# Expert stage of a vision-transformer kernel: units of 256 rows instead of 512

## The chip, the cores and the metric

The kernel runs on one core of a Trainium2 chip. Its engines are TensorE (PE; PEld is its weight load), VectorE (DVE), ScalarE (ACT), GpSimd (POOL) and SyncE (SP, which here only issues transfers), each with its own instruction queue that runs in order; semaphores tie them together. The metric is the device time of one execution in microseconds (us), lower is better.

## The reference

One transformer layer over 8 images of 1024 tokens with 256 channels: patches are embedded, an attention block is added, and then a mixture of experts. Only the last is touched by the change. Each of the 8192 tokens goes to its two best of eight experts; an expert is a layer of 256 to 512 with Gelu and one of 512 to 256.

```python
logits = jnp.einsum('bsd,de->bse', xn, Wr) + br
top_vals, top_idx = jax.lax.top_k(logits, K)          # K = 2 of E = 8
w = jax.nn.softmax(top_vals, axis=-1)
w_full = jnp.einsum('bsk,bske->bse', w, jax.nn.one_hot(top_idx, E, dtype=w.dtype))
y = jnp.zeros(x.shape[:-1] + (DOUT,), x.dtype)
for e in range(E):
    h = jax.nn.gelu(jnp.einsum('bsd,dh->bsh', xn, W1[e]) + b1[e], approximate=False)
    y_e = jnp.einsum('bsh,hd->bsd', h, W2[e]) + b2[e]
    y = y + y_e * w_full[..., e, None]
```

## The kernel before

The program runs four stages one after the other: `embed_and_project`, `orthonormal_operands`, `attention` and `experts`. At the end of attention every token is normalised, routed, and written twice (once for each of its experts) as a row of 260 numbers into a DRAM buffer `sorted_d`, which has a region for each expert. A row holds the 256 channels, the token's number, its experts and the ratio of its two weights.

The stage `experts` walks through these regions in units of 512 rows (`TB` = 4 tiles of 128). The number of units is fixed, 16,384 / 512 + 7 = 39, since each of the eight regions may end in a unit that is not full. Which expert and which rows a unit has is worked out on VectorE at the stage's start (`tab`, `tab_row`); regions are filled up with rows of padding (`pad_region`, nine stores), whose token number is out of range, so that the scatter leaves them out. Units beyond the last full one run on padding alone.

A unit u goes through these steps:

- SyncE loads the first-layer weights (`first_layer`, L1596), the rows (`rows_of`, L1587) and the second-layer weights with their bias (`second_layer`, L1606 and L1608), in this order, each into one of two buffers. Weights are held as a high and a low half-precision part, 512 KB for each layer. The load of the second layer waits until VectorE has taken the last output of unit u - 2, and the first-layer load of the next unit is queued behind it.
- TensorE transposes the rows (`x_of`, L1803), ScalarE applies scale and shift (`xf`, L1654) and casts the high part (`x_hi`, L1657), VectorE makes the low part (`low_part`, L1749).
- TensorE runs the first layer (`hidden`, L1815): for each of four blocks of 128 hidden numbers six products, whose moving side is the whole unit. ScalarE computes Gelu twice for each block (L1667 in single, L1671 in half precision), VectorE the low part (`low`, L1754).
- VectorE reads token numbers and weights out of the rows (`tails`, eight short operations, L1734 to L1745).
- TensorE runs the second layer (`outputs`, L1830): for each of the unit's tiles of 128 rows twelve products of 256 columns. VectorE adds the bias (L1765) and multiplies by the row's weight (L1770) into one of two sets of result buffers `y`.
- GpSimd adds each tile's 128 result rows to the output in DRAM with a scatter that accumulates (L1636). A token occurs in two experts, and an accumulating scatter must not meet another one of the same row, so GpSimd waits before a unit's first scatter until all scatters of the unit before have landed (`summed`).

The order on each engine is written out by hand. TensorE runs first layer u, transposes u + 1, second layer u - 1. VectorE runs, for each unit, the low part of Gelu, the tails of the next unit, and the outputs of the unit before, with the low part of the next unit's x among them. ScalarE runs Gelu of unit u and then the x of unit u + 1.

Of the kernel before, what the change touches and what calls it, by code (L numbers as in the profile page):

```python
# [678 lines left out]
def attention(nc, a, dr, hs, late, out):  # L679


    with ExitStack() as ctx:
        m = Maker(nc, ctx, "p3")
        NB = B * NT
        RS = N * B + 512
        WR = C + 4
# [805 lines left out]
def experts(nc, a, dr, late, out):  # L1492


    with ExitStack() as ctx:
        m = Maker(nc, ctx, "p4")
        TB = 4
        HT = F // P
        RS = N * B + 512
        WR = C + 4  # L1500
        NU = 2 * N * B // 512 + E - 1
        W1 = CK * F
        U32 = mybir.dt.uint32
        ident, norm, order, steps, below, counts = (late[n] for n in ("ident", "norm", "order", "steps", "below", "counts"))
        over = m.sb("over", [P, E, 16])
        units = m.sb("units", [P, E])
# [21 lines left out]
        gate = m.sb("gate", [P, 4, TB])  # L1528
        xf = m.sb("xf", [P, CK, 512])
        x_hi = m.sb("x_hi", [P, CK, 512], F16)  # L1530
        x_lo = m.sb("x_lo", [P, CK, 512], F16)
        g32 = m.sb("g32", [P, HT, 512])
        g_hi = m.sb("g_hi", [P, 2, HT, 512], F16)
        g_lo = m.sb("g_lo", [P, 2, HT, 512], F16)
        biased = m.sb("biased", [P, 2, C])
# [34 lines left out]
        def pad_region(eng, e):  # L1570

            row = eng.value_load(tab_row[0:1, 2 * P + e:2 * P + e + 1], min_val=0, max_val=E * RS - 512)  # L1572
            eng.dma_start(sorted_d[ds(row, 512)].rearrange("(t p) c -> p t c", p=P), pad[:]).then_inc(padded.sem, 16)

        @block.sync
        def _(sp):
            sp.wait_ge(pool_set.sem, 4)
            sp.dma_start(sorted_d[E * RS:E * RS + 512].rearrange("(t p) c -> p t c", p=P), pad[:]).then_inc(padded.sem, 16)
            sp.wait_ge(tab_in.sem, 2)
            def rows_of(u):  # L1580
                k = u % 2
                if u >= 2:

                    sp.wait_ge(ut_mm.sem, ut_mm.done(2 * (u - 2) + 1))
                    sp.wait_ge(tail_done.sem, tail_done.done(u - 2))
                row = sp.value_load(tab_row[0:1, P + u:P + u + 1], min_val=0, max_val=E * RS)
                sp.dma_start(rows[:, k], sorted_d[ds(row, 512)].rearrange("(t p) c -> p t c", p=P)).then_inc(row_in[k].sem, 16)  # L1587

            def first_layer(u):
                k = u % 2  # L1590
                e = sp.value_load(tab_row[0:1, u:u + 1], min_val=0, max_val=E - 1)
                if u >= 2:

                    sp.wait_ge(h_mm.sem, h_mm.done(4 * (u - 2) + 3))
                    sp.wait_ge(gh_done.sem, gh_done.done(4 * (u - 2) + 3))
                sp.dma_start(wt[:, k, :, 0:W1], weights_d[ds(e, 1), :, :, 0:W1].rearrange("o p k n -> (o p) k n")).then_inc(w1_in[k].sem, 16)  # L1596
                sp.dma_start(b1[:, k], a["b1"][ds(e, 1)].rearrange("o p n -> (o p) n")).then_inc(w1_in[k].sem, 16)
                return e

            def second_layer(u, e):  # L1600
                k = u % 2
                if u >= 2:

                    sp.wait_ge(y_mm.sem, y_mm.done(4 * (u - 2) + 3))
                    sp.wait_ge(biased_done.sem, biased_done.done(4 * (u - 2) + 3))
                sp.dma_start(wt[:, k, :, W1:2 * W1], weights_d[ds(e, 1), :, :, W1:2 * W1].rearrange("o p k n -> (o p) k n")  # L1606
                             ).then_inc(w2_in[k].sem, 16)
                sp.dma_start(b2[:, k], a["b2"][ds(e, 1)].rearrange("o p n -> (o p) n")).then_inc(w2_in[k].sem, 16)  # L1608

            e0 = first_layer(0)  # L1610
            for e in range(3):
                pad_region(sp, e)
            sp.wait_ge(padded.sem, padded.done(0))
            rows_of(0)
            second_layer(0, e0)
            rows_of(1)
            for u in range(1, NU):
                e = first_layer(u)
                if u + 1 < NU:
                    rows_of(u + 1)  # L1620
                second_layer(u, e)

        @block.gpsimd
        def _(pool):
            nc.gpsimd.memset(pad[:], 0.0).then_inc(pool_set.sem, 1)
            pool.wait_ge(pool_set.sem, 1)
            for c, by in ((C, float(1 << 20)), (C + 1, -1.0), (C + 2, -1.0)):
                nc.gpsimd.memset(pad[:, :, c:c + 1], by).then_inc(pool_set.sem, 1)
            flat = out.rearrange("t p c -> (t p) c")
            for u in range(NU):  # L1630
                if u:

                    pool.wait_ge(summed.sem, summed.done(u - 1))
                for t in range(TB):
                    pool.wait_ge(y_done.sem, y_done.done(4 * u + t))
                    nc.gpsimd.indirect_dma_start(flat[:, :], bass.IndirectOffsetOnAxis(ap=back[:, u % 4, t:t + 1], axis=0), y[u % 2][t][:], None,  # L1636
                                                 bounds_check=N * B - 1, oob_is_err=False, compute_op=ALU.add).then_inc(summed.sem, 16)
            pool.wait_ge(summed.sem, summed.done(NU - 1))

        @block.scalar  # L1640
        def _(act):
# [5 lines left out]
            def x_parts(u):  # L1647

                for c, ps in enumerate((ps_x, ps_r)):
                    act.wait_ge(ut_mm.sem, ut_mm.done(2 * u + c))  # L1650
                    if u and c == 0:

                        act.wait_ge(x_lo_done.sem, x_lo_done.done(u - 1))
                    nc.scalar.activation(xf[:, c, :], ps[:], ACT.Identity, bias=norm[:, 1, c:c + 1],  # L1654
                                         scale=norm[:, 0, c:c + 1]).then_inc(xf_done.sem, 1)
                act.wait_ge(xf_done.sem, xf_done.done(2 * u + 1))
                nc.scalar.copy(x_hi[:], xf[:]).then_inc(x_hi_done.sem, 1)  # L1657

            def hidden(u):

                act.wait_ge(w1_in[u % 2].sem, w1_in[u % 2].done(u // 2))
                for t in range(HT):
                    n = 4 * u + t
                    act.wait_ge(h_mm.sem, h_mm.done(n))
                    if u:
                        act.wait_ge(gl_done.sem, gl_done.done(n - 4))
                    nc.scalar.activation(g32[:, t, :], ps_h[t][:], ACT.Gelu, bias=b1[:, u % 2, t:t + 1])  # L1667
                    if u >= 2 and t == 0:

                        act.wait_ge(y_mm.sem, y_mm.done(4 * (u - 2) + 3))  # L1670
                    nc.scalar.activation(g_hi[:, u % 2, t, :], ps_h[t][:], ACT.Gelu, bias=b1[:, u % 2, t:t + 1]  # L1671
                                         ).then_inc(gh_done.sem, 1)
# [8 lines left out]
        def _(dve):  # L1681
# [16 lines left out]
            def step_of(name, ins):  # L1698
# [4 lines left out]

            link(nc.vector.tensor_tensor(over[:], counts[:].unsqueeze(2).broadcast_to([P, E, 16]),
                                         steps[:].unsqueeze(1).broadcast_to([P, E, 16]), ALU.is_gt))
            link(nc.vector.tensor_reduce(units[:], over[:], AX_X, ALU.add))
# [6 lines left out]
            link(nc.vector.tensor_tensor(small[:, 2:3], order[:, 1, 0:1], small[:, 1:2], ALU.subtract))  # L1713
            link(nc.vector.tensor_scalar(small[:, 3:4], small[:, 2:3], 512.0, None, ALU.mult))
            link(nc.vector.tensor_scalar(small[:, 4:5], small[:, 0:1], float(RS), small[:, 3:4], ALU.mult, ALU.add))
# [40 lines left out]
            def outputs(u, t):  # L1756
                if t == 0:
                    dve.wait_ge(tail_done.sem, tail_done.done(u))
                    dve.wait_ge(w2_in[u % 2].sem, w2_in[u % 2].done(u // 2))
                n = 4 * u + t  # L1760
                dve.wait_ge(y_mm.sem, y_mm.done(n))
# [13 lines left out]
            for u in range(NU + 1):  # L1775
# [4 lines left out]
                for t in range(TB):  # L1780
                    if u:
                        outputs(u - 1, t)
                    if t == 1 and u + 1 < NU:
                        low_part(u + 1)

        @block.tensor
        def _(pe):
# [18 lines left out]
            def hidden(u):  # L1806
                pe.wait_ge(w1_in[u % 2].sem, w1_in[u % 2].done(u // 2))
                pe.wait_ge(x_lo_done.sem, x_lo_done.done(u))
                for t in range(HT):
# [3 lines left out]
                    for c in range(CK):  # L1813
                        for wp, x in ((0, x_hi), (0, x_lo), (1, x_hi)):
                            last = pe.matmul(ps_h[t][:], wt[:, u % 2, wp, c * F + t * P:c * F + (t + 1) * P], x[:, c, :], start=(n == 0),  # L1815
                                             stop=(n == 3 * CK - 1))
                            n += 1
                    last.then_inc(h_mm.sem, 1)

            def outputs(u):  # L1820
                pe.wait_ge(w2_in[u % 2].sem, w2_in[u % 2].done(u // 2))
                pe.wait_ge(gl_done.sem, gl_done.done(4 * u + 3))
                for t in range(TB):
                    n = 4 * u + t
                    if n >= 2:
# [19 lines left out]
def program(nc, a, out):  # L1845
    with ExitStack() as ctx:
        m = Maker(nc, ctx, "all")
        hs = m.sb("h", [P, TILES, C])
        late = {"counts": m.sb("counts", [P, E]), "ident": m.sb("ident", [P, P]), "norm": m.sb("norm", [P, 2, CK]),
                "order": m.sb("order", [P, 2, P]), "steps": m.sb("steps", [P, 16]), "below": m.sb("below", [P, E, E])}  # L1850

# [8 lines left out]
        parts_d = dram("parts_d", [B, 2 * HD, 2, 2, 2, 4, N], F16)  # L1860
        sorted_d = dram("sorted_d", [E * (N * B + 512) + 512, C + 4])
        weights_d = dram("weights_d", [E, P, 2, 8, C], F16)
# [76 lines left out]
```

## Time and profile before

| | |
|---|---|
| median of 3 runs | 4709.1 us (4708.78 to 4710.11) |
| profiled execution, own time | 4708.81 us |
| its span in the trace | 4707.0 us |
| TensorE busy over the span | 4232.9 us, 90% |
| VectorE, ScalarE, GpSimd busy | 76%, 68%, 63% |
| granted TensorE clock, mean | 0.956 |
| first scatter to the output | at 4247.6 us |

Times in the trace count from the span's start. The shares are averages over stages with different limits: the attention takes the span from about 600 to 4190 us, the expert stage the last 520 us. What a change in the expert stage is worth is to be read from rows of that stage.

### The profile page before, as it was taken

To read this page: it belongs to the slowest core of one execution; us is meant where nothing else is said; L and a number is where in the kernel's file an instruction comes from. 1 tells how busy PE (TensorE), PEld (TensorE's weight loads), DVE (VectorE), ACT (ScalarE), POOL (GpSimd) and SP (SyncE) were. 2 spreads that over 40 slices of the span, in tenths; PEclk is the share of its full clock that TensorE was granted. 3 is DMA by queue.
4 is the path that set the end of the run, shared out by engine and by line. 5 is a ranking of instruction groups with operands and counts; after the bars stand their busy time and mean duration, and the time that the engine had idled before them with its cause. 6 is when DMAs were issued, how large, how long until landed. Compare 5 with 4: busy or idle time off the path is not lost. (4 is left out here: it accounts for less than half of the span.)

```text
span 4707.0 us, 159912 instructions
## 1 busy us (share of the span) xinstructions
PE 4232.9 (90%) x62981; PEld 2674.2 (57%) x62981; DVE 3573.2 (76%) x7409; ACT 3182.3 (68%) x5119; POOL 2945.7 (63%) x1966
## 2 busy tenths in 40 slices
PE   7861389999999999999999999999999999959997
PEld 4530156656665666566656656665666566636665
DVE  6668378878887888788878878887888788846665
ACT  1210278777787787778778777777887777736664
POOL 1124067767776777677767767776777677725555
PEclk9985699999999999999999999999999999979999
DMA  3350810010001000100010010001000100027884
GB/s 110 117 148 22 245 40 17 17 37 22 20 16 42 17 16 18 42 16 18 18 42 16 17 34 27 16 16 42 20 16 17 42 16 18 16 90 173 196 197 112
DMA packets 331949, 249.35 MB, mean 53 GB/s; under 512 B 180103, under 2 KB 292664, under 8 KB 326600
## 3 DMA queue, kind: packets, MB, share of 16 engines
q1 hardware_dynamic: 299816, 210.12, 16.6%
q0 software_dynamic: 28608, 33.86, 3.8%
q10 hardware_dynamic: 3424, 4.07, 0.3%
q8 instruction: 57, 0.93, 0.1%
q14 instruction: 44, 0.36, 0.0%
HBM read 140.63 MB, written 102.57 MB: 52 GB/s over the span
## 5 line engine op out<-in xcount | busy, mean ns | idle before, releaser
L936 POOL TENSOR_TENSOR p_s_l<-p_dd,p_s_h 128x1024 f16<-128x1024 f32 x512 | 1101.2, 2151 | 778.0 <-DVE p_s_h L1141 776.7
L1056 ACT ACTIVATE p_p<-p_ps_a,p_st 128x512 f32<-128x512 f32 x1024 | 705.6, 689 | 722.9 <-DVE p_st L1150 679.2
L938 POOL TENSOR_TENSOR p_s_l<-p_gg,p_s_h 128x1024 f16<-128x1024 f32 x512 | 1100.8, 2150 | 63.5 <-ACT p_gg L1028 63.5
L1360 PE MATMUL p_ps_d<-p_keys,p_q_bd 128*32 128x512 f16 x12288 | 786.0, 390 | 46.6 <-DMA p_keys<-parts_d 29.5
L1360 PE MATMUL p_ps_g<-p_keys,p_q_bd 128*32 128x512 f16 x12288 | 759.9, 382 | 23.2 <-DMA p_keys<-parts_d 22.8
L1145 DVE TENSOR_REDUCE p_mx<-p_ps_a 128x1 f32<-128x512 f32 x1024 | 698.4, 682 | 99.1 <-PE p_ps_a L1381 99.1
L1193 DVE COPY p_pt<-p_ps_t 128x1024 f32<-128x1024 f32 x512 | 622.1, 1215 | 27.8 <-PE p_ps_t L1401 27.8
L1134 DVE TENSOR_TENSOR p_s_l<-p_ps_d,p_s_h 128x1024 f16<-128x1024 f32 x512 | 623.2, 1217 | 21.9 <-ACT p_s_h L1020 14.7
L1381 PE MATMUL p_ps_a<-p_s_h,p_mix_h 64*64 64x512 f16 x6144 | 611.1, 386 | 13.6 <-issue 13.5
L1381 PE MATMUL p_ps_a<-p_s_h,p_mix_l 64*64 64x512 f16 x6144 | 599.8, 378 | 0.0
L1360 PEld LDWEIGHTS p_ps_g<-p_keys,p_q_bd 128*32 128x32 f16 x12288 | 451.2, 137 | 244.9 <-DMA p_keys<-parts_d 28.8
L1141 DVE CAST p_s_h<-p_dd 128x1024 f16<-128x1024 f32 x512 | 368.5, 720 | 266.0 <-ACT p_dd L1016 258.3
L1360 PEld LDWEIGHTS p_ps_d<-p_keys,p_q_bd 128*32 128x32 f16 x12288 | 408.3, 140 | 279.6 <-issue 98.8
L1401 PE MATMUL p_ps_t<-p_ident,p_p 128*128 128x128 f32 x4096 | 560.1, 280 | 2.1 <-DVE p_pt L1193 2.1
L1401 PEld LDWEIGHTS p_ps_t<-p_ident,p_p 128*128 128x128 f32 x4096 | 438.8, 141 | 212.7 <-issue 210.4
L1016 ACT ACTIVATE p_dd<-p_ps_d 128x1024 f32<-128x1024 f32 x512 | 520.8, 1017 | 55.3 <-PE p_ps_d L1360 54.5
L1024 ACT ACTIVATE p_s_h<-p_ps_g 128x1024 f16<-128x1024 f32 x512 | 535.3, 1045 | 27.2 <-PE p_ps_g L1360 27.2
L1028 ACT ACTIVATE p_gg<-p_ps_g 128x1024 f32<-128x1024 f32 x512 | 536.1, 1047 | 0.0
L1020 ACT CAST p_s_h<-p_ps_d 128x1024 f16<-128x1024 f32 x512 | 517.5, 1011 | 0.0
L1381 PE MATMUL p_ps_a<-p_s_l,p_mix_h 64*64 64x512 f16 x6144 | 421.0, 377 | 1.0 <-issue 1.0
L1636 POOL DMA_INDIRECT out<-p_y,p_back x156 | 255.4, 1637 | 256.2 <-DMA out<-p_y,p_back 126.2
L1381 PEld LDWEIGHTS p_ps_a<-p_s_h,p_mix_h 64*64 64x64 f16 x6144 | 182.7, 106 | 246.8 <-issue 147.9
(215 smaller groups left out, 5819.6 us busy)
## 6 DMA issues: line engine op xcount, KB each, us to landing
p_wt<-weights_d SPq DMA_DIRECT2D x78, 512.0 KB, 3.9
p_rows<-sorted_d SPq DMA_DIRECT2D x39, 520.0 KB, 6.6
qr_qt<-parts_d SPq DMA_DIRECT2D x32, 512.0 KB, 8.6
p_q_bd<-parts_d SPq DMA_DIRECT2D x512, 32.0 KB, 2.2
p_keys<-parts_d SPq DMA_DIRECT2D x128, 128.0 KB, 3.4
all_h<-p_hc SPq DMA_DIRECT2D x64, 128.0 KB, 2.2
v_d<-p_vs SPq DMA_DIRECT2D x64, 128.0 KB, 2.0
parts_d<-p_qt_hi SPq DMA_DIRECT2D x32, 256.0 KB, 3.2
```

The lines of the kernel that those rows point to most:

```text
L936: nc.gpsimd.tensor_tensor(s_l[:, k, 1], dd[:], s_h[:, k, 1], ALU.subtract).then_inc(rl_done.sem, 1)
L938: nc.gpsimd.tensor_tensor(s_l[:, k, 2], gg[:], s_h[:, k, 2], ALU.subtract).then_inc(gl_done.sem, 1)
L1016: nc.scalar.activation(dd[:], ps_d[:], ACT.Square, scale=DX).then_inc(dd_done.sem, 1)
L1024: nc.scalar.activation(s_h[:, k, 2], ps_g[:], ACT.Square, scale=GX)
L1028: nc.scalar.activation(gg[:], ps_g[:], ACT.Square, scale=GX).then_inc(gg_done.sem, 1)
L1056: nc.scalar.activation(p[:, g % 2, x], ps_a[:, x], ACT.Exp, scale=1 / MX, bias=st[:, 0, g, x:x + 1], accum_out=st[:, 1, g, x:x + 1]).then_ ...
L1134: nc.vector.tensor_tensor(s_l[:, k, 0], ps_d[:], s_h[:, k, 0], ALU.subtract).then_inc(dl_done.sem, 1)
L1145: nc.vector.tensor_reduce(mx[:, g % 2, x:x + 1], ps_a[:, x], AX_X, ALU.max).then_inc(mx_done.sem, 1)
L1193: nc.vector.tensor_copy(pt[:].rearrange("p t m o (g x n) -> p g x (t m o) n", x=2, n=OC)[:, g], ps_t[:].rearrange("p (x t) (m n) -> p x (t ...
L1360: last_mm = pe.matmul(ps[c * 32:(c + 1) * 32, mh], q_bd[:, g // 4, kind * 4 + qp * 2 + hq].rearrange("p h m -> p (h m)")[:, 2 * (g % 4) + ...
L1381: last_mm = pe.matmul(ps_a[mh * 64:(mh + 1) * 64, x], w[x * 64:(x + 1) * 64, kind], f[x * 64:(x + 1) * 64, k, kind, mh], start=(n == 0), s ...
L1401: last_mm = pe.transpose(ps_t[:, t, :], p[:, g % 2, t // 4, t % 4 * P:(t % 4 + 1) * P], ident[:])
```

## The change

A unit has 256 rows in place of 512 (`TB` = 2), and there are 16,384 / 256 + 7 = 71 units in place of 39. Blocks of x, of the hidden numbers and of padding are half as wide, the table of thresholds that counts an expert's units has 32 steps in place of 16, and the counts of the semaphores follow. VectorE's low part of the next x stands behind the first of two output tiles, where it stood behind the second of four. Weight loads, biases, the number of rows in one scatter, and the order of the steps on the engines stay. The core of the diff (the other lines put `UR` or `TB` where 512 or 4 stood):

```diff
-        TB = 4
+        TB = 2
+        UR = TB * P
         HT = F // P
-        RS = N * B + 512
+        RS = N * B + UR
         WR = C + 4
-        NU = 2 * N * B // 512 + E - 1
+        NU = 2 * N * B // UR + E - 1
...
-        over = m.sb("over", [P, E, 16])
+        over = m.sb("over", [P, E, 32])
...
-        xf = m.sb("xf", [P, CK, 512])
-        x_hi = m.sb("x_hi", [P, CK, 512], F16)
-        x_lo = m.sb("x_lo", [P, CK, 512], F16)
-        g32 = m.sb("g32", [P, HT, 512])
+        xf = m.sb("xf", [P, CK, UR])
+        x_hi = m.sb("x_hi", [P, CK, UR], F16)
+        x_lo = m.sb("x_lo", [P, CK, UR], F16)
+        g32 = m.sb("g32", [P, HT, UR])
...
-                sp.dma_start(rows[:, k], sorted_d[ds(row, 512)].rearrange("(t p) c -> p t c", p=P)).then_inc(row_in[k].sem, 16)
+                sp.dma_start(rows[:, k], sorted_d[ds(row, UR)].rearrange("(t p) c -> p t c", p=P)).then_inc(row_in[k].sem, 16)
...
-                    sp.wait_ge(y_mm.sem, y_mm.done(4 * (u - 2) + 3))
-                    sp.wait_ge(biased_done.sem, biased_done.done(4 * (u - 2) + 3))
+                    sp.wait_ge(y_mm.sem, y_mm.done(TB * (u - 2) + TB - 1))
+                    sp.wait_ge(biased_done.sem, biased_done.done(TB * (u - 2) + TB - 1))
...
                 for t in range(TB):
-                    pool.wait_ge(y_done.sem, y_done.done(4 * u + t))
+                    pool.wait_ge(y_done.sem, y_done.done(TB * u + t))
                     nc.gpsimd.indirect_dma_start(flat[:, :], bass.IndirectOffsetOnAxis(ap=back[:, u % 4, t:t + 1], axis=0), y[u % 2][t][:], None,
...
                 for t in range(TB):
                     if u:
                         outputs(u - 1, t)
-                    if t == 1 and u + 1 < NU:
+                    if t == 0 and u + 1 < NU:
                         low_part(u + 1)
...
-                            last = pe.matmul(ps_h[t][:], wt[:, u % 2, wp, c * F + t * P:c * F + (t + 1) * P], x[:, c, :], start=(n == 0),
+                            last = pe.matmul(ps_h[t][:, 0:UR], wt[:, u % 2, wp, c * F + t * P:c * F + (t + 1) * P], x[:, c, :], start=(n == 0),
```

On GpSimd, this is where the scatters of the stage begin (`p_pad` is the block of padding, `p_y` the results, `p_back` the token numbers; behind each row stand the semaphores that it waits for). Before:

```order
L1625 MEMSET p_pad 128x1040
L1628 MEMSET p_pad 128x4 [waits p4_pool_set]
L1628 MEMSET p_pad 128x4 x2
L1636 DMA out<-p_y,p_back 8192x256 [waits p4_y_done] x4
L1636 DMA out<-p_y,p_back 8192x256 [waits p4_y_done,p4_summed]
L1636 DMA out<-p_y,p_back 8192x256 [waits p4_y_done] x3
```

The same place now:

```order
L1626 MEMSET p_pad 128x520
L1629 MEMSET p_pad 128x2 [waits p4_pool_set]
L1629 MEMSET p_pad 128x2 x2
L1637 DMA out<-p_y,p_back 8192x256 [waits p4_y_done] x2
L1637 DMA out<-p_y,p_back 8192x256 [waits p4_y_done,p4_summed]
L1637 DMA out<-p_y,p_back 8192x256 [waits p4_y_done]
```

The wait for the scatters of the unit before (`p4_summed`) stood before every fourth scatter and now stands before every second one.

On VectorE, one unit's outputs and what follows them, in the middle of the stage. Before:

```order
L1765 TENSOR_TENSOR p_biased<-p_ps_y,p_b 128x256 [waits p4_y_mm,p4_y_done,p4_w2_in1,p4_tail_done]
L1770 TENSOR_SCALAR p_y<-p_biased,p_gate 128x256 [waits p4_summed,p4_biased_done]
L1765 TENSOR_TENSOR p_biased<-p_ps_y,p_b 128x256 [waits p4_y_done,p4_y_mm]
L1770 TENSOR_SCALAR p_y<-p_biased,p_gate 128x256 [waits p4_biased_done]
L1749 TENSOR_TENSOR p_x_lo<-p_xf,p_x_hi 128x1024 [waits p4_x_hi_done]
L1765 TENSOR_TENSOR p_biased<-p_ps_y,p_b 128x256 [waits p4_y_done,p4_y_mm]
L1770 TENSOR_SCALAR p_y<-p_biased,p_gate 128x256 [waits p4_biased_done]
L1765 TENSOR_TENSOR p_biased<-p_ps_y,p_b 128x256 [waits p4_y_done,p4_y_mm]
L1770 TENSOR_SCALAR p_y<-p_biased,p_gate 128x256 [waits p4_biased_done]
L1754 TENSOR_TENSOR p_g_lo<-p_g,p_g_hi 128x512 [waits p4_gh_done] x4
```

The same place now:

```order
L1766 TENSOR_TENSOR p_biased<-p_ps_y,p_b 128x256 [waits p4_y_mm,p4_y_done,p4_w2_in0,p4_tail_done]
L1771 TENSOR_SCALAR p_y<-p_biased,p_gate 128x256 [waits p4_summed,p4_biased_done]
L1750 TENSOR_TENSOR p_x_lo<-p_xf,p_x_hi 128x512 [waits p4_x_hi_done]
L1766 TENSOR_TENSOR p_biased<-p_ps_y,p_b 128x256 [waits p4_y_done,p4_y_mm]
L1771 TENSOR_SCALAR p_y<-p_biased,p_gate 128x256 [waits p4_biased_done]
L1755 TENSOR_TENSOR p_g_lo<-p_g,p_g_hi 128x256 [waits p4_gh_done] x4
```

The low part of the next x (`p_x_lo`) has one output tile ahead of it where it had two, and is half as wide, as is the low part of Gelu (`p_g_lo`); the output operations themselves are as wide as before.

## Rows read from the trace of the kernel before

**Rows 1.** Windows of 100 us, whole core: busy us (instructions) by engine; clock, DMA.
```profile
core 0: us, PE busy (x) PEld busy (x) DVE busy (x) ACT busy (x) POOL busy (x), PEclk, DMA share, GB/s
...
4400.00:4500.00 100.00, 100.00 (x711) 69.77 (x709) 67.70 (x188) 65.71 (x98) 57.84 (x36) 1.00 0.82 198
```

**Rows 2.** Chain that ended last, one unit: start us, us, engine, line.
```profile
4306.12 5.18 PE p_ps_h L1815 x24
4311.30 0.44 PE p_ps_x L1803 x4
...
4312.17 5.34 PE p_ps_y L1830 x48
```

**Rows 3.** Timeline of GpSimd, one unit: start us, us, instruction [idle before, releaser].
```profile
4445.18 1.55 POOL L1636 DMA_INDIRECT out<-p_y,p_back  x1 [4.39 <-DMA out<-p_y,p_back]
4447.04 1.97 POOL L1636 DMA_INDIRECT out<-p_y,p_back  x1 [0.30 <-issue]
...
4451.17 1.55 POOL L1636 DMA_INDIRECT out<-p_y,p_back  x1 [0.30 <-issue]
```

**Rows 4.** Chain that ended last, two landings of a unit's last scatter.
```profile
4622.93 7.36 DMA out<-p_y,p_back
...
4691.55 2.73 DMA out<-p_y,p_back
```

**Rows 5.** Timeline of GpSimd, first scatter of the first and last unit.
```profile
4247.61 2.52 POOL L1636 DMA_INDIRECT out<-p_y,p_back  x1 [57.09 <-DVE p_y L1770]
...
4695.05 1.55 POOL L1636 DMA_INDIRECT out<-p_y,p_back  x1 [1.95 <-DMA out<-p_y,p_back]
```

**Rows 6.** Chain that ended last, start of the stage: padding, first first layer.
```profile
4204.21 9.56 DMA sorted_d<-p_pad
...
4223.48 6.62 PE p_ps_h L1815 x24
```

**Rows 7.** Windows of 4 us, whole core, late in the stage; columns as in rows 1.
```profile
4628.00:4632.00 4.00, 0.76 (x8) 0.45 (x6) 1.54 (x10) 0.82 (x1) 0.94 (x1) 1.00 0.64 183
4632.00:4636.00 4.00, 4.00 (x23) 2.94 (x22) 2.85 (x6) 0.00 (x0) 3.39 (x3) 0.57 0.30 33
...
4692.00:4696.00 4.00, 0.00 (x0) 0.00 (x0) 0.00 (x0) 0.00 (x0) 2.05 (x2) 0.50 0.02 0
```

**Rows 8.** Transfers: what, queue, count, KB of each, median us to landing.
```profile
p_wt<-weights_d SPq DMA_DIRECT2D x78, 512.0 KB, 3.9
p_rows<-sorted_d SPq DMA_DIRECT2D x39, 520.0 KB, 6.6
...
p_b<-in_b SPq DMA_DIRECT2D x39, 128.0 KB, 3.9
...
out<-p_y,p_back POOLq DMA_INDIRECT x156, 5.5
```

**Rows 9.** Timeline of TensorE, ScalarE and VectorE in one unit.
```profile
4442.80 0.38 PE L1815 MATMUL p_ps_h<-p_x_hi,p_wt 128*128 128x512 f16 x1
...
4444.35 0.69 ACT L1667 ACTIVATE p_g<-p_ps_h,p_b 128x512 f32<-128x512 f32 x1 [3.86 <-PE p_ps_h L1815]
4444.94 0.68 ACT L1671 ACTIVATE p_g_hi<-p_ps_h,p_b 128x512 f16<-128x512 f32 x1
...
4449.48 0.69 DVE L1754 TENSOR_TENSOR p_g_lo<-p_g,p_g_hi 128x512 f16<-128x512 f32 x1 [0.60 <-ACT p_g_hi L1671]
...
4450.82 1.04 ACT L1657 CAST p_x_hi<-p_xf 128x1024 f16<-128x1024 f32 x1
...
4451.06 0.42 DVE L1765 TENSOR_TENSOR p_biased<-p_ps_y,p_b 128x256 f32<-128x256 f32 x1
...
4452.52 1.22 DVE L1749 TENSOR_TENSOR p_x_lo<-p_xf,p_x_hi 128x1024 f16<-128x1024 f32 x1
```

**Rows 10.** Timeline of SyncE's queue, one unit's two weight loads.
```profile
4443.64 0.58 SPq L1606 DMA_DIRECT2D p_wt<-weights_d  x1
...
4445.70 0.58 SPq L1596 DMA_DIRECT2D p_wt<-weights_d  x1
```

More of the change, by code:

```diff
@@ L684, in attention @@
         NB = B * NT
-        RS = N * B + 512
+        RS = N * B + 256
         WR = C + 4
@@ L1496, in experts @@
         m = Maker(nc, ctx, "p4")
-        TB = 4
+        TB = 2
+        UR = TB * P
         HT = F // P
-        RS = N * B + 512
+        RS = N * B + UR
         WR = C + 4
-        NU = 2 * N * B // 512 + E - 1
+        NU = 2 * N * B // UR + E - 1
         W1 = CK * F
@@ L1528, in experts @@
         gate = m.sb("gate", [P, 4, TB])
-        xf = m.sb("xf", [P, CK, 512])
-        x_hi = m.sb("x_hi", [P, CK, 512], F16)
-        x_lo = m.sb("x_lo", [P, CK, 512], F16)
-        g32 = m.sb("g32", [P, HT, 512])
-        g_hi = m.sb("g_hi", [P, 2, HT, 512], F16)
-        g_lo = m.sb("g_lo", [P, 2, HT, 512], F16)
+        xf = m.sb("xf", [P, CK, UR])
+        x_hi = m.sb("x_hi", [P, CK, UR], F16)
+        x_lo = m.sb("x_lo", [P, CK, UR], F16)
+        g32 = m.sb("g32", [P, HT, UR])
+        g_hi = m.sb("g_hi", [P, 2, HT, UR], F16)
+        g_lo = m.sb("g_lo", [P, 2, HT, UR], F16)
         biased = m.sb("biased", [P, 2, C])
@@ L1570, in pad_region @@
         def pad_region(eng, e):
-            row = eng.value_load(tab_row[0:1, 2 * P + e:2 * P + e + 1], min_val=0, max_val=E * RS - 512)
-            eng.dma_start(sorted_d[ds(row, 512)].rearrange("(t p) c -> p t c", p=P), pad[:]).then_inc(padded.sem, 16)
+            row = eng.value_load(tab_row[0:1, 2 * P + e:2 * P + e + 1], min_val=0, max_val=E * RS - UR)
+            eng.dma_start(sorted_d[ds(row, UR)].rearrange("(t p) c -> p t c", p=P), pad[:]).then_inc(padded.sem, 16)
         @block.sync
@@ L1577, in _ @@
             sp.wait_ge(pool_set.sem, 4)
-            sp.dma_start(sorted_d[E * RS:E * RS + 512].rearrange("(t p) c -> p t c", p=P), pad[:]).then_inc(padded.sem, 16)
+            sp.dma_start(sorted_d[E * RS:E * RS + UR].rearrange("(t p) c -> p t c", p=P), pad[:]).then_inc(padded.sem, 16)
             sp.wait_ge(tab_in.sem, 2)
@@ L1653, in x_parts @@
                         act.wait_ge(x_lo_done.sem, x_lo_done.done(u - 1))
-                    nc.scalar.activation(xf[:, c, :], ps[:], ACT.Identity, bias=norm[:, 1, c:c + 1],
+                    nc.scalar.activation(xf[:, c, :], ps[:, 0:UR], ACT.Identity, bias=norm[:, 1, c:c + 1],
                                          scale=norm[:, 0, c:c + 1]).then_inc(xf_done.sem, 1)
@@ L1666, in hidden @@
                         act.wait_ge(gl_done.sem, gl_done.done(n - 4))
-                    nc.scalar.activation(g32[:, t, :], ps_h[t][:], ACT.Gelu, bias=b1[:, u % 2, t:t + 1])
+                    nc.scalar.activation(g32[:, t, :], ps_h[t][:, 0:UR], ACT.Gelu, bias=b1[:, u % 2, t:t + 1])
                     if u >= 2 and t == 0:
-                        act.wait_ge(y_mm.sem, y_mm.done(4 * (u - 2) + 3))
-                    nc.scalar.activation(g_hi[:, u % 2, t, :], ps_h[t][:], ACT.Gelu, bias=b1[:, u % 2, t:t + 1]
+                        act.wait_ge(y_mm.sem, y_mm.done(TB * (u - 2) + TB - 1))
+                    nc.scalar.activation(g_hi[:, u % 2, t, :], ps_h[t][:, 0:UR], ACT.Gelu, bias=b1[:, u % 2, t:t + 1]
                                          ).then_inc(gh_done.sem, 1)
@@ L1702, in step_of @@
                 ins.then_inc(step_done.sem, 1)
-            link(nc.vector.tensor_tensor(over[:], counts[:].unsqueeze(2).broadcast_to([P, E, 16]),
-                                         steps[:].unsqueeze(1).broadcast_to([P, E, 16]), ALU.is_gt))
+            link(nc.vector.tensor_tensor(over[:], counts[:].unsqueeze(2).broadcast_to([P, E, 32]),
+                                         steps[:].unsqueeze(1).broadcast_to([P, E, 32]), ALU.is_gt))
             link(nc.vector.tensor_reduce(units[:], over[:], AX_X, ALU.add))
@@ L1713, in _ @@
             link(nc.vector.tensor_tensor(small[:, 2:3], order[:, 1, 0:1], small[:, 1:2], ALU.subtract))
-            link(nc.vector.tensor_scalar(small[:, 3:4], small[:, 2:3], 512.0, None, ALU.mult))
+            link(nc.vector.tensor_scalar(small[:, 3:4], small[:, 2:3], float(UR), None, ALU.mult))
             link(nc.vector.tensor_scalar(small[:, 4:5], small[:, 0:1], float(RS), small[:, 3:4], ALU.mult, ALU.add))
@@ L1759, in outputs @@
                     dve.wait_ge(w2_in[u % 2].sem, w2_in[u % 2].done(u // 2))
-                n = 4 * u + t
+                n = TB * u + t
                 dve.wait_ge(y_mm.sem, y_mm.done(n))
@@ L1823, in outputs @@
                 for t in range(TB):
-                    n = 4 * u + t
+                    n = TB * u + t
                     if n >= 2:
@@ L1849, in program @@
         late = {"counts": m.sb("counts", [P, E]), "ident": m.sb("ident", [P, P]), "norm": m.sb("norm", [P, 2, CK]),
-                "order": m.sb("order", [P, 2, P]), "steps": m.sb("steps", [P, 16]), "below": m.sb("below", [P, E, E])}
+                "order": m.sb("order", [P, 2, P]), "steps": m.sb("steps", [P, 32]), "below": m.sb("below", [P, E, E])}
         def dram(name, shape, dt=F32):
@@ L1860, in program @@
         parts_d = dram("parts_d", [B, 2 * HD, 2, 2, 2, 4, N], F16)
-        sorted_d = dram("sorted_d", [E * (N * B + 512) + 512, C + 4])
+        sorted_d = dram("sorted_d", [E * (N * B + 256) + 256, C + 4])
         weights_d = dram("weights_d", [E, P, 2, 8, C], F16)
@@ L1923 @@
         "order": np.stack([np.triu(np.ones((P, P), np.float32), 1), rows(np.zeros(P, np.float32)) + np.arange(P, dtype=np.float32).reshape(P, 1)], axis=1),
-        "steps": rows(np.arange(16, dtype=np.float32) * 512),
+        "steps": rows(np.arange(32, dtype=np.float32) * 256),
         "below": np.broadcast_to(np.tril(np.ones((E, E), np.float32)), (P, E, E)),
```

## Prediction

> **What bounds the kernel now.** Only the stage after the attention is touched, so I cut the span there first. In the windows of that stage [rows 1] TensorE is busy for all of 4400 to 4500 at a granted clock of 1.00, and the DMA engines stand at 0.82. The chain of waits for one unit [rows 2] then shows what fills TensorE: the first layer takes 5.18 us (24 products of 512 columns), the transposes 0.44 us on each of two banks (the twin row is the same), the second layer 5.34 us (48 products of 256 columns). That is 11.4 us a unit, and in the middle of the stage units do follow each other at that distance. So far TensorE is the bound.
>
> The next look is at who is nearly late, because a unit of half the size halves TensorE's work and not everybody's. GpSimd adds each unit to the output in four scatters, and before the first one of a unit it waits until all four of the unit before have landed. Its timeline [rows 3] shows scatters 1.86 us apart within a unit (4445.18 to 4447.04), and 4.39 us of idle time before the first, ended by the landing. In the chain [rows 4] the last scatter of a unit landed 7.36 us after its start at 4622.93, late in the stage, and 2.73 us after it at 4691.55, when nothing else moved any more. The next unit's first scatter starts at 4695.05 [rows 5], 0.77 us after that landing. So GpSimd's round of a unit is 3 x 1.86 + L + 0.77 = 6.35 us + L, where L is the landing of its last scatter. With L = 5.0 that is 11.4 us, as long as TensorE's round. With 7.36 it is 13.7 us: there the scatters are the bound already. From the first scatter at 4247.61 [rows 5] to the first of unit 39 at 4695.05 are 38 steps of 11.77 us on average: TensorE's 11.4 us with a few units of 13 to 15 us in it.
>
> **What the change removes.** 71 units of 256 rows are 18,176 rows against 39 x 512 = 19,968, so 9% fewer rows are padded through all steps. A unit's work on TensorE goes by columns: 24 products of 256 columns at the second layer's own price, 5.34 / 48 = 0.111 us, are 2.67 us; half of the transposes 0.44 us; 24 products of the second layer 2.67 us. Together 5.78 us. 71 such rounds would be 410 us against 39 x 11.4 = 445 us, a gain of 34 us if TensorE stayed the bound.
>
> The start gets shorter, since the first scatter of all waits for a pipeline that fills with half-size units. Nine blocks of padding are stored before the first rows are read, and the wait for the last of these stores is 9.56 us [rows 6]: half the bytes, so some 5 us less. Two first layers are run through on the way (6.62 us and one like it): 6.6 us less. The transposes, Gelu and casts of units 0 and 1 are half as wide too, and the same rows show those steps as a chain of pieces of about 1 us: I take another 6 us. That is 18 us, bounds 10 and 22. At the end two scatters fewer follow the first of the last unit, 3.7 us less.
>
> **What it adds, and where.** Three loops go round once a unit, whatever its size.
>
> First, GpSimd. A unit has two scatters of 128 rows each, as large as before, so the number of scatters falls only from 156 to 142, but the waits for a landing rise from 38 to 70. The round is 1.86 + L + 0.77 = 2.63 us + L. What is queued behind that wait on GpSimd is only the next scatter; VectorE waits for it two units later before it may overwrite a result buffer, and everything else follows VectorE. L is the term that decides. Its bounds are rows: 2.73 us with nothing else moving (though the window around it shows 0 GB/s [rows 7], so that scatter had hardly a row to write) and 7.36 us. The median of all 156 scatters is 5.5 us [rows 8]. I take 5.5, because the traffic that surrounds it stays about the same, as follows.
>
> Second, the DMA traffic. Each unit loads its expert's weights whole, twice 512 KB and 130 KB of biases, however few rows it has; the rows shrink from 520 to 260 KB [rows 8] and the scattered rows from 512 to 256 KB. So a unit moves 1.67 MB instead of 2.19 MB, and the stage 119 MB instead of 85 MB. At 2.19 MB in 11.4 us the engines were 0.82 busy [rows 1]; in proportion, 1.67 MB keeps them 0.82 x 11.4 x 1.67 / 2.19 = 7.1 us busy. At a round of 8.1 us that is 0.88, a little more than now, which is why I take the median of all scatters and not the lower landing that makes today's round fit 11.4 us. In a round of 5.78 us the transfers would not fit at all.
>
> Third, VectorE with ScalarE and TensorE. VectorE makes the low half of x for the next unit behind the outputs of the unit before (the operation at 4452.52 [rows 9]), TensorE's first layer waits for it, ScalarE's Gelu for that, VectorE's low half of Gelu for that, and then come the tails, the outputs and the next low half of x, in this order in one queue. For the new size: low half of x of 512 columns, priced as the Gelu low half, 0.69 us, and 0.1 us to TensorE. The first Gelu began 1.55 us after its first layer did (TensorE 4442.80, ScalarE 4444.35 [rows 9]), of which six products of 5.18 / 24 us are 1.30 us, so now 0.25 + 6 x 0.111 = 0.91 us. Eight activations follow, of 512 columns 0.69 us each and 0.59 us apart; the cast of 1024 columns takes 1.04 us, so 256 columns take 0.50 us and come 0.41 us apart: the last ends 3.4 us after the first began. Then 0.42 us for the last low half (256 columns, the price of the output addition at 4451.06), 0.89 us for the tails (4450.17 to 4451.06, eight operations on a few numbers that get no shorter) and half of the 1.46 us from the first output to the cast. Sum 0.79 + 0.91 + 3.4 + 0.05 + 0.42 + 0.89 + 0.73 = 7.2 us. The same loop in the kernel before hides within TensorE's 11.4 us; now it is longer than TensorE's 5.78 us.
>
> The weight loads form no loop of their own above these. SyncE issues the second layer's load when VectorE has taken the last output of two units before, the first layer's load 2.06 us later (4443.64 and 4445.70 [rows 10]), and its landing takes 3.9 us [rows 8]: some 6 us after that output, against a round of 7.2 us or more. It would be late from a landing of about 5 us; I cost it at nothing and keep it as a risk upwards.
>
> **The sum.** A run is the first scatter, the rounds, the end and what lies around the span. Before: 4247.6 + 38 x 11.77 + 12.0 (4695.05 to the span's end at 4707.0) + 1.8 = 4708.8 us, the profiled execution's own time, 0.3 us from the median of 4709.1. After: (4247.6 - 18) + 70 P + (12.0 - 3.7) + 1.8 = 4239.7 + 70 P. The longest of the loops gives P: the scatters' 2.63 + 5.5 = 8.13 us against 7.2, 7.1 and 5.78. So 4239.7 + 569 = 4809 us. Each 0.1 us in P is 7 us. The change breaks even at P = 6.70 us, that is at L = 4.07 us, provided that VectorE's loop were shorter than that as well.
>
> **The rivals.** (a) Landings fall to 4.6 us or less, because two scatters are in flight instead of three; then VectorE's loop is the bound at 7.2 us: 4744 us, and up to P = 7.6, 4772 us. For it: in the middle of the stage the last landing was already about 5.0. Against: the DMA engines get fuller.
>
> (b) Landings of 6.5 to 7.4 us. Where the scatters were the bound before, between 4577 and 4643, the last scatter of a unit was issued 2 us behind the weight loads and landed after 6.2 to 7.4 us, the 7.36 of [rows 4] among them. In the new kernel VectorE waits for the scatters in every unit, so loads and scatters keep that phase. P = 9.1 to 10.0, 4880 to 4940 us. Against: then the engines have pauses again.
>
> (c) TensorE's clock. With TensorE idle 2 to 3 us in each round, it might be granted the lower level, as in 4632 to 4636, which shows 0.57 after a stretch with 0.76 us of work in 4 [rows 7]. At 1.2 instead of 2.4 GHz the first layer takes 2.67 us longer, and VectorE's loop 9.9 us: 4930 us. Against: the pauses here are shorter than that one.
>
> (d) The other side: TensorE stays the bound at 5.78 us, 4239.7 + 405 = 4644 us, faster by 65 us. The mechanism is a landing that doesn't grow with the load, 3.1 us at most, with VectorE's loop priced 1.4 us too long. By the 2.73 us of [rows 4] the scatters' round is 5.36 us, which would allow it; the median of 5.5 and the 0.82 of the DMA engines speak against it.
>
> The Trainium skill, in "DMA: Bandwidth & Descriptors", section "Anatomy of one DMA — SWDGE (gpsimd) path", prices a transfer of this path at a constant 2.0 us plus its bytes at 436 GB/s, which for 128 rows of 1 KB would be 2.3 us, and with it case (d). The trace does not agree where it matters: 2.73 us is close, 5.5 us in the median is not. The section "Issuing engines are not separate DMA queues" of the same page says that transfers of all issuing engines interleave on the same 16 DMA engines, which is the side that the 5.5 us take.
>
> **How the numbers follow.** The forecast, P from 7.6 to 9.1 (landing 5.0 to 6.5): 57%. (a) 21%, (b) 12%, (c) 5%, (d) 5%. The time is that of the forecast at the median landing, 4809 us. The range runs from VectorE's loop, 4744 us, to the middle of (b), P = 9.65, 4915 us; out of it are (c), (d), half of (b) and a little of (a) below 7.2. A measurement here can tell 0.2%, 9.4 us, from no change: only P from 6.57 to 6.83 would be that, between (a) and (d), 2% taken from these two. Faster 4%, same 2%, slower 94%.
>
> **What the profile would show.** Right: 71 units about 8 us apart; GpSimd's idle time before every first scatter ended by the landing, with about L - 1.55 + 0.77 us; scatters landing after 5 to 6 us; TensorE with pauses of 2 us or more in front of the first layer, released by the low half of x, at a clock of 1.00; DMA share 0.85 or more; the first scatter near 4230. If VectorE is found waiting for ScalarE and no longer for landings, and rounds are 7.2 us, it is (a). Rounds of 9 us or more with a clock of 1.00 are (b), with a clock well under 1.00 (c). TensorE without pauses would make the prediction wrong altogether.

## The result, and the profile after

The changed kernel takes 4825.2 us in the median (4821.4 to 4835.6, 4 runs) against 4709.6 us, a ratio of 1.0249 with a 95% interval of 1.0231 to 1.0267. It is 116 us slower; 4809 was predicted, with a range of 4744 to 4915. In two of the experiments below one execution each ran far longer at a low granted clock (5618 us at 0.736 with half of the weights, 19,117 us at 0.209 with three edits together), and the medians leave these two out.

In the profiled execution (4824.09 us, span 4821.2) the first scatter stands at 4234.51 and that of the last unit at 4814.11, 70 rounds of 8.28 us. The sum of the prediction with measured terms: 4234.5 + 70 x 8.28 + 7.1 to the end of the span + 2.9 around it = 4824.1 us. Predicted were 4229.6 + 70 x 8.13 + 8.3 + 1.8.

Windows of the stage, columns as in [rows 1]:

```profile
core 0: us, PE busy (x) PEld busy (x) DVE busy (x) ACT busy (x) POOL busy (x), PEclk, DMA share, GB/s
...
4300.00:4400.00 100.00, 78.04 (x682) 66.97 (x680) 60.22 (x222) 59.94 (x145) 41.28 (x26) 0.98 0.88 221
4400.00:4500.00 100.00, 76.81 (x590) 62.65 (x588) 53.45 (x200) 52.95 (x124) 36.12 (x24) 0.88 0.81 198
```

TensorE, busy for all of such a window before, is now busy for 77 to 78 us of 100, and its granted clock is below 1.00. The DMA engines move slightly more than before, 198 to 221 GB/s against 198.

The timeline of GpSimd, three units, beside [rows 3]:

```profile
4517.75 1.55 POOL L1637 DMA_INDIRECT out<-p_y,p_back  x1 [4.15 <-DVE p_y L1771]
4519.61 1.55 POOL L1637 DMA_INDIRECT out<-p_y,p_back  x1 [0.30 <-issue]
4526.44 1.55 POOL L1637 DMA_INDIRECT out<-p_y,p_back  x1 [5.28 <-DMA out<-p_y,p_back]
4528.30 1.55 POOL L1637 DMA_INDIRECT out<-p_y,p_back  x1 [0.30 <-issue]
4535.53 1.62 POOL L1637 DMA_INDIRECT out<-p_y,p_back  x1 [5.68 <-DMA out<-p_y,p_back]
```

Two scatters, a wait of 5 us, two scatters: GpSimd stands still for longer than it works, as the new order of its queue says. The landing of the last one can be read in the chain that ended last, beside [rows 4], and from 4400 to 4600 two thirds of the chain are such landings:

```profile
4519.61 6.06 DMA out<-p_y,p_back
...
4528.30 6.46 DMA out<-p_y,p_back
```

4528.30 + 6.46 + 0.77 is 4535.53, the start of the next unit's first scatter: the round of 2.63 us plus the landing. The landings on this stretch of the chain run from 3.7 to 7.3 us; the two shown are longer than the average. From 4600 to 4700 the chain runs over the weight loads too: 37% of it are landings of scatters, 15% the bias load `b1`, 12% the first layer.

The waits of the whole stage show this second thing, which the prediction had at nothing (engine, line, waited for: us in all, times, longest):

```profile
POOL out L1637 <- DMA out<-p_y,p_back: 281.8, 59, 6.5
...
PE p_ps_h L1816 <- DMA p_b<-in_b: 107.0, 49, 4.2
...
PE p_ps_h L1816 <- issue: 24.8, 21, 4.4
...
DVE p_back L1735 <- DMA out<-p_y,p_back: 12.3, 7, 3.3
...
PE p_ps_h L1816 <- DVE p_x_lo L1750: 2.1, 1, 2.1
```

49 waits of TensorE at a first layer are put down to its bias (`b1`, the load of 2 KB issued right behind the first-layer weights). The semaphore that it waits for there (`w1_in`) counts the 512 KB of weights and the 2 KB together; TensorE's products use the weights only, the bias is for ScalarE. No run counts the two apart, so what the bias alone costs is not shown. Only one wait is put down to the low half of x, but there are more of these: of the 21 pauses under `issue`, for which the profile names no releaser, the one that ends at 4429.14 ends 0.10 us after VectorE has made the low half of x (4428.36, 0.68 us). Which of the two waits is the bound, the scatters' or the load's, the profile alone doesn't say: 281.8 and 107.0 us may be one cause and its echo, or two bounds of like size. The experiments ask that.

The transfers, beside [rows 8]:

```profile
p_wt<-weights_d SPq DMA_DIRECT2D x142, 512.0 KB, 4.0
p_rows<-sorted_d SPq DMA_DIRECT2D x71, 260.0 KB, 4.7
...
p_b<-in_b SPq DMA_DIRECT2D x71, 128.0 KB, 4.3
```

and the 142 scatters landed after 5.5 us in the median, as before.

### The profile page after: what moved, and what is told of

Same layout as the page of the kernel before. It is cut to its first block and busy times, and to the rows that moved or that the text cites. A ratio compares the mean times of both kernels' runs of the same rounds, so it can differ in the third digit from the quotient of the medians.

```text
span 4821.2 us, 162906 instructions
## 1 busy us (share of the span) xinstructions
PE 4240.0 (88%) x63553; PEld 2743.9 (57%) x63553; DVE 3602.6 (75%) x7797; ACT 3222.4 (67%) x5471; POOL 2914.5 (60%) x1952
## 5 line engine op out<-in xcount | busy, mean ns | idle before, releaser
L1637 POOL DMA_INDIRECT out<-p_y,p_back x142 | 225.1, 1585 | 400.8 <-DMA out<-p_y,p_back 281.8
L1816 PE MATMUL p_ps_h<-p_x_hi,p_wt 128*128 128x256 f16 x1136 | 238.5, 307 | 134.0 <-DMA p_b<-in_b 107.0
```

## Experiments

Each was timed beside the kernel before on its chip (4712 us in the median of these). Theory 1 is the prediction's, the scatters' round; theory 2 puts the weight loads in its place; theory 3 VectorE's loop.

**The wait alone, in the kernel before.** One more wait, every byte as it was:

```diff
                 for t in range(TB):
+                    if t == 2:
+                        pool.wait_ge(summed.sem, 16 * (4 * u + 2))
                     pool.wait_ge(y_done.sem, y_done.done(4 * u + t))
```

> The kernel before (512 rows, 39 units), with one wait added: GpSimd also waits for the landing of a unit's first two scatters before its third. As many waits for a landing as 78 half-size units would have, with all transfers and all other work as before. Theory 1: a unit's round is 2 x (2.63 + L), at L = 5.5 us 16.3 us, so 38 x (16.3 - 11.8) = 170 us more, about 4880 us; at L = 4.5 us 14.3 us and about 4805. Theory 2: nothing changes, 4709 us, since no byte is added.

Measured: 4883.2 us, ratio 1.0368 (1.0350 to 1.0385), 171 us more. The scatters' round is a real price: twice 2.63 us plus a landing in each unit. First scatters at 4248.19 and 4866.20 make rounds of 16.26 us, so a landing takes the 5.5 us that were put in, on average. Nothing of the weights was changed for it. So far theory 1.

**The wait loosened, in the changed kernel.** Odd units scatter into a second buffer with a semaphore of its own, and VectorE's waits for landings follow. The sum of the two buffers is left out.

```diff
-            flat = out.rearrange("t p c -> (t p) c")
+            flat = [out.rearrange("t p c -> (t p) c"), dr["out2"]]
...
-                if u:
-                    pool.wait_ge(summed.sem, summed.done(u - 1))
+                if u >= 2:
+                    pool.wait_ge(summed[u % 2].sem, summed[u % 2].done(u // 2 - 1))
...
-                    nc.gpsimd.indirect_dma_start(flat[:, :], ...
+                    nc.gpsimd.indirect_dma_start(flat[u % 2][:, :], ...
```

> The changed kernel (256 rows), but units with an odd number scatter into a second buffer, so that a unit's first scatter waits for the landing of two units before and not of the one before. The final sum of the two buffers is left out. Bytes, loads and numbers of scatters stay. Theory 1 (the scatters' round of 2.63 us plus landing is the bound): the round falls to the next loop, VectorE's 7.2 us or a late weight load, so 4740 to 4775 us against 4825. Theory 2 (the weight loads, that is bytes and their landing, are the bound: TensorE waits 107 us for them): nothing changes, 4810 to 4830 us.

Measured: 4838.6 us, ratio 1.0271 (1.0254 to 1.0288). Theory 1 alone is refuted: GpSimd stands in no wait for a landing any more, and the time is no shorter. The chain that ended last shows what has taken its place. One stretch of it, from VectorE's last output of a unit to the same two units later (SPq is SyncE's issuing):

```profile
4441.53 0.34 DVE p_biased L1767
...
4442.07 0.56 SPq L1607
...
4444.08 0.56 SPq L1597
...
4444.83 5.87 DMA p_b<-in_b
...
4450.74 3.77 PE p_ps_h L1817 x18
...
4458.85 0.34 DVE p_biased L1767
```

The output releases the second-layer load; the first-layer load is issued 2 us later and `b1` behind it; `b1`, the last of a queue of 1.15 MB, lands 5.87 us after its issue; only then does the first layer of the next unit begin. Its Gelu, the tails and the outputs of the unit before follow it in VectorE's order, and these outputs release the next load but one. The way round is 4458.85 - 4441.53 = 17.3 us for two units, 8.66 a unit. The rounds limp: the SyncE timeline of this run has second-layer loads at 4442.07, 4448.85, 4459.39 and 4466.17, so 6.8 and 10.5 us in turn. In the long ones TensorE's pause costs it its clock:

```profile
4448.00:4449.00 1.00, 0.00 (x0) 0.00 (x0) 0.96 (x3) 0.00 (x0) 0.46 (x1) 1.00 1.09 223
4449.00:4450.00 1.00, 0.00 (x0) 0.00 (x0) 0.03 (x1) 0.00 (x0) 1.00 (x1) 1.00 0.71 209
4450.00:4451.00 1.00, 0.26 (x2) 0.20 (x3) 0.00 (x0) 0.00 (x0) 0.70 (x2) 0.84 0.66 157
4451.00:4452.00 1.00, 1.00 (x7) 0.69 (x6) 0.00 (x0) 0.00 (x0) 0.95 (x1) 0.50 0.88 256
```

After this pause of 3.27 us (TensorE's timeline has it end at 4450.74) the granted clock stands at 0.50, the 1.2 GHz level, and the first layer begins on it (6 to 7 products a us in place of 11 to 12). This is a part of the way round: 18 products take 3.77 us in the chain, where at 0.111 us each they would take 2.0, so about 1.8 of the 17.3 us are the clock's.

**The load loosened, in the changed kernel.** Rows and first-layer weights of unit u + 1 ahead of the second-layer weights of unit u:

```diff
+            e = first_layer(1)
             for u in range(1, NU):
-                e = first_layer(u)
+                e_next = e
                 if u + 1 < NU:
                     rows_of(u + 1)
+                    e_next = first_layer(u + 1)
                 second_layer(u, e)
+                e = e_next
```

> The changed kernel with all its work, but SyncE issues the rows and the first-layer weights of unit u + 1 ahead of the second-layer weights of unit u, so that the first-layer load no longer stands behind the wait for the outputs of unit u - 2. Theory A (two loops of about 8.2 us each, the scatters' round and the weight loads' two-unit loop; each holds the time up alone): TensorE's wait for the loads (107 us) goes, the time does not, 4800 to 4825 us. Theory B (the late weight loads are the bound and the scatters only follow): 7.2 us a round, 4745 to 4765 us.

Measured: 4857.7 us, ratio 1.0314 (1.0297 to 1.0332), 32 us slower than the changed kernel. Theory 2 alone falls too: TensorE's wait for `b1` is gone from the waits, and no time with it. Its pauses stand under `issue` now, and each of the 71 first layers starts 0.10 us after the low half of x, which in VectorE's queue stands behind waits for the scatters. The scatters hold it up, and more than before:

```profile
POOL out L1640 <- DMA out<-p_y,p_back: 348.7, 65, 6.6
...
PE p_ps_h L1819 <- issue: 144.4, 69, 4.1
DVE p_back L1738 <- DMA out<-p_y,p_back: 81.6, 53, 3.1
```

First scatters at 4231.20 and 4847.22 make rounds of 8.80 us, so some 6.2 us from a last scatter's start to its landing. The expectation's 4800 to 4825 took the landing as it was.

**Both loosened, no byte taken away.** The two edits above together:

> Both loops loosened with no byte taken away: odd units scatter into a second buffer (the final sum of the two buffers is left out) and the first-layer weights are issued ahead. Theory A: the next loop is VectorE's, 7.2 us, beside 7.1 us of transfers, so 4740 to 4775 us. Theory C (the DMA engines are full at 8.2 us a round, and neither wait mattered): 4810 us or more.

Measured: 4710.4 us, ratio 0.9996 (0.9987 to 1.0006), so 115 us less than the changed kernel, where each edit alone made it slower (by 13 and 32 us), and less than the 4740 to 4775 expected. Theory A is shown: there are two loops of 8.3 to 8.8 us, and each alone holds the time. The DMA engines were never the bound at 8.2 us; they move 253 GB/s here at a share of 0.94:

```profile
4400.00:4500.00 100.00, 85.83 (x767) 74.24 (x765) 67.99 (x253) 66.52 (x162) 46.11 (x30) 1.00 0.94 253
```

The rounds are regular, 6.73 us (first scatters at 4226.77 and 4697.87), below the 7.2 that I had put on VectorE's loop, and TensorE pauses 0.94 us before each first layer, again until 0.10 us after the low half of x, at a clock of 1.00. The final sum that is left out would come on top, so this is no better kernel.

**VectorE's loop.** First in the changed kernel by itself, then on top of the run before:

```diff
+                if u + 1 < NU:
+                    low_part(u + 1)
                 for t in range(TB):
                     if u:
                         outputs(u - 1, t)
-                    if t == 0 and u + 1 < NU:
-                        low_part(u + 1)
```

> The changed kernel, but VectorE makes the low half of the next x ahead of the outputs of the unit before, not behind the first of them: 0.73 us out of VectorE's loop. Theory 1: no change, within 10 us of 4825. Theory 3 (VectorE's loop with ScalarE and TensorE is the bound): 70 x 0.73 = 51 us less, 4775 us.

Measured: 4819.2 us, ratio 1.0227 (1.0208 to 1.0247), rounds of 8.28 us as in the changed kernel. Theory 3 falls.

> As the run before (odd units into a second buffer, the sum left out; first-layer weights ahead), and VectorE makes the low half of the next x ahead of the outputs, 0.73 us out of its loop. If VectorE's loop is what is left, 40 to 50 us less than the run before. If the transfers are what is left (7.1 us), less than 10 us.

Measured: 4679.8 us, ratio 0.9927 (0.9907 to 0.9947), 31 us less than the run before and rounds of 6.26 us, with the DMA engines at 1.03 and 271 GB/s. Less than the 40 to 50 us expected, more than the 10 of the transfers: VectorE's loop was what was left, and what is left behind it is near, TensorE being busy 93 us in 100.

**The weight traffic.** From the third unit on each load brings half of the columns in one run, 16 of 1024 in two others. The cut for the first layer, with half; the second layer's load is cut likewise:

```diff
+                wn = W1 if u < 2 else W1 // 2
-                sp.dma_start(wt[:, k, :, 0:W1], weights_d[ds(e, 1), :, :, 0:W1]...
+                sp.dma_start(wt[:, k, :, 0:wn], weights_d[ds(e, 1), :, :, 0:wn]...
```

> The changed kernel, but from the third unit on only half of the columns of each layer's weights are loaded (the others are left from an earlier unit, so products are of the wrong weights; the work is the same). 1.17 MB a unit instead of 1.67. Theory 1: the time falls by as much as the scatter's landing falls; if the load that runs beside it makes the landing long, from 5.6 to some 4.5 us, so a round of 7.2 us and 4745 to 4775 us. If the landing stays at 5.6, no change. Theory 2: TensorE's wait for the loads goes, 4740 to 4770 us whatever the landing does.

Measured: 4748.3 us, ratio 1.0062 (1.0040 to 1.0085). Both waits get shorter, the landing to 4.3 us in the median and TensorE's wait for `b1` to 44 us; rounds of 7.28 us. This run can't tell the theories apart; it shows that both hang on the same bytes.

> The changed kernel with every wait it has, but from the third unit on a weight load brings only 16 columns of each layer (the rest is left from an earlier unit, so products are of the wrong weights; the work is the same). If it is the weight traffic that makes the scatter's landing long, the landing falls to about 4 us, the scatters' round to 6.6 us, and VectorE's loop of 6.8 us (measured with both waits loosened) is left: about 4715 us. If the landing is long by itself (the scatters against each other and the rows), it stays above 5 us and the time above 4775 us.

Measured: 4715.3 us, ratio 1.0007 (0.9998 to 1.0017), as expected. The landing of all scatters, in this run and then in the changed kernel:

```profile
DMA to landing us min/median/max: 2.7/4.1/5.4
```

```profile
DMA to landing us min/median/max: 2.7/5.5/7.3
```

1.4 us of the median landing are the weights', 4.1 us are there without them. GpSimd waits for VectorE now about as often as for a landing (41 and 29 times), at rounds of 6.86 us.

> As the run before (weight loads of 16 columns from the third unit on), and VectorE makes the low half of the next x ahead of the outputs. VectorE's loop is then 6.3 us; with a landing of 4 us the scatters' round of 6.6 us is the bound, about 4700 us; with one of 3.5 us VectorE's, about 4680 us.

Measured: 4730.4 us, ratio 1.0044 (1.0027 to 1.0061). A miss: 15 us slower than the run before, where 15 to 35 less was expected. GpSimd waits for a landing in 64 of its rounds, and rounds are 6.94 us, so the last landing takes 4.3 us and not 4.0. Why it is longer with x ahead of the outputs was not traced.

**The reordered loads in the kernel before**, as a candidate that does all the work:

> The kernel before (512 rows) with all its work and the same reordering on SyncE: rows and first-layer weights ahead. Theory A: units where TensorE is the bound stay at 11.4 us; the few units of 13 to 15 us, where the last scatter lands behind the weight loads, get shorter if the loads move out of the scatter's way, up to 15 us in all (11.8 to 11.4 us a unit): 4695 to 4712 us.

Measured: 4708.6 us, ratio 0.9995 (0.9985 to 1.0005): no difference that can be told. No run that does all the work beat the kernel before.

## Why the prediction was right, and where it was wrong

- **TensorE's gain of 34 us** was not had: TensorE pauses for some 2 us in each round. Its price of 5.78 us a unit is borne out, as in the run with rounds of 6.26 us TensorE is busy for 92.7 of 100 us, 5.8 us a round. No run had rounds that short, so that the gain could be had is not shown.
- **The scatters' round, 2.63 us + L.** The form is shown twice: by the chain after (4528.30 + 6.46 + 0.77 = 4535.53) and by the wait put into the kernel before (170 us said, 171 measured). L came out at 8.28 - 2.63 = 5.65 us on average against the 5.5 taken; a little of this is no landing, since in 11 rounds GpSimd waited last for VectorE. That the median of all scatters was so near is partly luck: with the loads moved ahead the median over all was 5.1 us, and the last scatter of a unit, the one that counts, took 6.2 us. That what a landing costs depends on which load it meets is an inference from that run, and not shown.
- **The weight loads "form no loop of their own above these", cost nothing.** This step failed. The load that TensorE waits for is not the 3.9 us of the second-layer weights at the head of the queue [rows 8], but the end of a queue of 1.15 MB: `b1` landed 5.1 us after its own issue in the median of the changed kernel, 5.87 in the chain above. And counted from one output to the outputs of two units later the way is 17.3 us. It was a loop of 8.5 us a unit (the time with the scatters' wait loosened: first scatters at 4233.60 and, 70 units later, at 4827.99), a little above the scatters' 8.28, which is why that run came out slower still. That the forecast hit all the same was luck in this part: the loop left out was about as long as the one priced. With the scatters' wait loosened it was 4839 us, not the 4744 of rival (a). That rival was wrong as an answer to short landings.
- **VectorE's loop, 7.2 us.** Mis-sized: 6.73 us measured with both waits loosened. One round of that run shows where (low half of x, first layer, first and last Gelu, first output, next low half of x):

```profile
4442.93 0.68 DVE L1754 TENSOR_TENSOR p_x_lo<-p_xf,p_x_hi 128x512 f16<-128x512 f32 x1
...
4443.72 0.27 PE L1820 MATMUL p_ps_h<-p_x_hi,p_wt 128*128 128x256 f16 x1 [0.94 <-issue]
...
4444.62 0.47 ACT L1672 ACTIVATE p_g<-p_ps_h,p_b 128x256 f32<-128x256 f32 x1 [2.20 <-PE p_ps_h L1820]
...
4447.13 0.52 ACT L1676 ACTIVATE p_g_hi<-p_ps_h,p_b 128x256 f16<-128x256 f32 x1
...
4448.99 0.43 DVE L1770 TENSOR_TENSOR p_biased<-p_ps_y,p_b 128x256 f32<-128x256 f32 x1
...
4449.72 0.69 DVE L1754 TENSOR_TENSOR p_x_lo<-p_xf,p_x_hi 128x512 f16<-128x512 f32 x1
```

  The steps are 0.79 + 0.90 + 3.03 + 1.34 + 0.73 = 6.79 us, where 0.79 + 0.91 + 3.4 + 1.36 + 0.73 were predicted. The order of steps and every other term are as predicted; the eight activations take 3.03 us and not 3.4, since they come 0.36 us apart and not 0.41. (What the prediction calls the cast, at 4452.52 [rows 9], is VectorE's low half of x.) The break-even of 6.70 us a round was nearer than it looked.
- **DMA traffic.** 7.1 us of transfers in a round were too dear by a little: at 6.26 us a round the engines still kept up, at 271 GB/s. The direction was right: taking the weights away shortens the landing by 1.4 us. That the transfers of SyncE and GpSimd interleave on the same engines, as the Trainium skill says in "DMA: Bandwidth & Descriptors", section "Issuing engines are not separate DMA queues", agrees with this: 5.5 against 4.1 us. The estimate of 2.3 us that follows from the section "Anatomy of one DMA — SWDGE (gpsimd) path" of the same page of the Trainium skill was reached by no scatter here; the shortest took 2.7 us.
- **The clock.** I expected 1.00 throughout. The windows after have 0.88 to 0.98. It goes with the pauses: with both loops loosened it is 1.00, and rounds of 9.9 us were not the rule, so rival (c) as it was priced was not the cause. But the clock is a term of the load loop, about 1.8 of its 17.3 us for two units. Without it that loop would be some 7.8 us a unit (an estimate from the chain above; no run shows it), less than the scatters' 8.28. "A clock of 1.00" as a sign of the forecast was wrong, "released by the low half of x" holds for some pauses only, and a DMA share of 0.85 or more for two of the four windows from 4300 to 4700 (0.81 to 0.90).
- **Start and end.** The first scatter came 13.1 us earlier, not 18 (bounds 10 to 22), the end took 7.1 us and not 8.3. With 10 us from the longer rounds and 1 us around the span, these make the 15 us by which the profiled run lies above 4809.

## What to carry to other kernels

When a unit is halved, list every wait that occurs once a unit, and each load whose size does not follow the unit, and work each out as a loop of its own, from an event to the same event of a later unit; a loop may span two units, and the load that counts is the last of its queue. If removing one suspected wait changes nothing, that does not clear it: here loosening either of two waits gave nothing and both together 115 us. A cost hidden under a bound of 11.4 us has to be priced again when that bound falls to 5.8.

## What was not expected

- TensorE waited at 49 of 71 first layers until a transfer of 2 KB had landed, 5.1 us after its issue in the median: it ends a queue of 1.15 MB, on the semaphore of the weights ahead of it.
- Issuing loads earlier made the kernel slower by 32 us (4858 against 4825); by the rounds, the landing of a unit's last scatter grew from 5.65 to 6.2 us.
- With the scatters' wait loosened, rounds alternate between 6.8 and 10.5 us, and TensorE's clock falls to 0.50 in the long ones; the load loop of two units shows itself in that limp. The changed kernel limps too, if less: its second-layer loads at 4500.26, 4507.15, 4517.05 and 4523.83 are 6.9, 9.9 and 6.7 us apart.
